# Two moves on TensorE and a change of engine in the last stage of a fused attention, mixture and recurrence kernel

**Profile.** How to read it: one execution, slowest core, us unless ns; L and a number is a source line. 1 busy time by engine, 2 the same in 40 slices (tenths; PEclk the granted TensorE clock), 3 DMA queues, 4 the chain that set the end, 5 groups by cost and what they waited for, 6 DMA issues and landing times.

```text
span 1413.1 us, 37484 instructions
## 1 busy us (share of the span) xinstructions
PE 1365.8 (97%) x13436; PEld 1169.6 (83%) x13436; DVE 931.2 (66%) x2179; ACT 715.4 (51%) x1712; POOL 617.1 (44%) x1152
## 2 busy tenths in 40 slices
PE   7999999999999999999999999989999999999995
PEld 6888888788988888888888899767878788887875
DVE  5888888474455555555555522476888888888763
ACT  4666666214444444444444342344566556666653
POOL 3655665233212121212121111656677777776443
PEclk9999999999999999999999999999999999999998
DMA  5433434352111111111111132621211221111000
GB/s 163 126 114 117 126 113 128 118 181 68 42 46 42 42 50 42 39 42 47 42 42 50 39 99 81 183 59 46 62 46 55 61 61 55 47 58 47 9 10 31
DMA packets 88725, 99.93 MB, mean 71 GB/s; under 512 B 12576, under 2 KB 75808, under 8 KB 88544
## 3 DMA queue, kind: packets, MB, share of 16 engines
q1 hardware_dynamic: 80928, 78.92, 18.0%
q0 software_dynamic: 6240, 17.05, 4.1%
q10 hardware_dynamic: 1376, 1.57, 0.3%
HBM read 63.68 MB, written 33.82 MB: 69 GB/s over the span
## 4 chain that ended last, share of the span: by engine, by line
PE 87%; ACT 4%; issue 4%; DVE 3%; POOL 1%; DVEq 0%; another core or an unknown queue 0%; DMA 0%; POOLq 0%; ACTq 0%; SPq 0%
PE wa_Y L1202 11%; PE wa_P L1060 11%; PE wa_qv L1060 6%; PE la_G L1527 4%; PE wa_xk L1060 4%; PE la_E L1654 3%; PE wa_Y L450 2%; PE la_E L1766 2%; PE wa_S L1089 2%; PE wa_xk L501 2%; PE la_O L1527 2%; PE wa_S L437 2%; PE wa_qv L510 2%; PE wa_Z L475 2%; PE wa_qv L513 2%
## 5 line engine op out<-in xcount | busy, mean ns | idle before, releaser
L1024 POOL COPY slot_idx<-source 128x1 int32<-128x1 int32 x58 | 22.1, 380 | 390.0 <-PE wa_Z L1193 374.9
L1060 PE MATMUL wa_P<-ex_xT,lane_w 128*128 128x128 f32 x1440 | 170.7, 275 | 0.0
L1202 PE MATMUL wa_Y<-w,ex_gT 128*128 x720 | 166.2, 380 | 1.3 <-DVE ex_gT L1274 1.0
L1060 PEld LDWEIGHTS wa_P<-ex_xT,lane_w 128*128 128x128 f32 x1440 | 165.7, 192 | 0.2 <-issue 0.2
L1202 PEld LDWEIGHTS wa_Y<-w,ex_gT 128*128 128x128 f32 x720 | 132.1, 190 | 18.7 <-issue 3.0
L1060 PEld LDWEIGHTS wa_qv<-ex_xT,lane_w 128*128 128x128 f32 x720 | 90.6, 191 | 17.9 <-issue 17.4
L1060 PE MATMUL wa_qv<-ex_xT,lane_w 128*128 128x128 f32 x720 | 103.6, 280 | 0.0
L1272 DVE TENSOR_TENSOR ex_gT<-ex_gT,wa_xk 128x256 f32<-128x256 f32 x60 | 25.0, 417 | 103.5 <-ACT ex_gT L1234 103.5
L1232 ACT ACTIVATE ex_gT<-wa_qv 128x256 f32<-128x256 f32 x60 | 23.1, 384 | 138.1 <-PE wa_qv L1060 138.0
L2123 POOL DMA_INDIRECT la_a<-yg,place x64 | 70.0, 1093 | 44.3 <-DMA yg<-ex_yo 17.6
L1346 POOL TENSOR_TENSOR la_ln_rs<-la_ln_ve,consts 128x1 f32<-128x1 f32 x128 | 83.7, 654 | 10.7
(11 more groups left out here) (330 smaller groups left out, 3536.1 us busy)
## 6 DMA issues: line engine op xcount, KB each, us to landing
yg<-ex_yo SPq DMA_DIRECT2D x60, 128.0 KB, 1.7
w<-in_w SPq DMA_DIRECT2D x16, 384.0 KB
w<-in_w SPq DMA_DIRECT2D x16, 352.0 KB, 3.1
w<-in_w SPq DMA_DIRECT2D x16, 320.0 KB, 4.1
wa_xa<-in_x SPq DMA_DIRECT2D x32, 128.0 KB, 2.1
x<-wa_xo SPq DMA_DIRECT2D x32, 128.0 KB, 1.7
xn<-wa_xn SPq DMA_DIRECT2D x32, 128.0 KB, 1.9
xn1T<-wa_x1T SPq DMA_DIRECT2D x32, 128.0 KB, 2.2
```

The source lines that it names most:

```text
L1060: o = e.matmul(out, lane_w[:, i % 2, k, at:at + P], B[i % 2]["xT"][:, k, :], start=(k == 0), stop=(k == KC - 1))
L1202: o = e.matmul(yb[:, 0:C], gT[:, k, :], w2[:, bass.ds(KF * y + k, 1), :], start=(k == 0), stop=(k == KF - 1))
```

**Old kernel.**

- median of 3 runs: 1414.19 us
- the profiled execution: 1414.88 us, span 1413.1 us
- TensorE (PE) busy: 1365.8 us, 97%
- VectorE (DVE) busy: 931.2 us, 66%
- ScalarE (ACT) busy: 715.4 us, 51%
- GpSimd (POOL) busy: 617.1 us, 44%
- mean granted TensorE clock: 0.994

**Task.**

```
f1: window attention (16 heads, windows of 64)
f2: mixture of 8 experts, the best 2 a token, plus a shared expert: silu(t @ a) * (t @ c) @ b
f3: linear attention with rotated keys and queries, causal, no softmax; out = (att @ Wo) * sigmoid(x @ G1 @ G2); norm; gamma, beta
f4: two recurrent steps (the first axis of x, of length 2, is time), for 2048 rows of 256:
    ft = sigmoid(xt @ wf.T + c @ uf.T + bf);  it = sigmoid(xt @ wi.T + c @ ui.T + bi)
    gt = tanh(xt @ wc.T + c @ uc.T + bc);     c = ft * c + it * gt
    h  = tanh(xt @ wo.T + c_final @ uo.T + bo)
```

**Change tried.** It has three parts, all in the last stage.

1. In odd steps up to s = 34 (13 steps) the tile's own share of the forget product (`wf`) stands ahead of the wait for c1, and the state's share (`uf`) behind it.
2. The rank 16 transpose stands ahead of the shared units instead of behind them. Both occur in one step for s = 4 to 8 (tiles 0 to 4).
3. The output norm of pairs 12, 13 and 14 (ON_ACT = 12) is done by VectorE in one `tensor_scalar` a tile, (h - mean) * hrs, instead of by ScalarE; GpSimd no longer makes `hnm` for them. VectorE's place for it is behind its work on the state of tile s-10.

```diff
         DRAIN = NT + 5
+        ON_ACT = (DRAIN - 13) // 2
...
-                for j in late(s):
-                    if s >= 1:
-                        late_units(e, j)
                 for i in tile(s, 4, NT):
                     e.wait_ge(S["hg"], i + 1)
                     e.wait_ge(S["v"], i + 1)
                     e.transpose(bE[:, 1, 2 * C - P:2 * C], B[i % 2]["hg"][:], ident).then_inc(S["hTp"], 1)
+                for j in late(s):
+                    if s >= 1:
+                        late_units(e, j)
...
                     elif t % 2:
+                        gate_part(e, t, ((0, "f"),), bG, 0, False)
                         e.wait_ge(S["cc"], t)
-                        gate(e, t, ((0, "f"),), bG, 0)
+                        gate_part(e, t, ((0, "f"),), bG, 0, True)
...
                 for u in pair(s, 13):
-                    if u == PAIRS - 1:
-                        p = H[u % 2]
-                        e.wait_ge(S["rsh"], 4 * u + 2)
-                        for q in range(2):
+                    p = H[u % 2]
+                    if u >= ON_ACT:
+                        e.wait_ge(S["rsh"], 2 * ON_ACT + 2 * u + 2)
+                    for q in range(2):
+                        if ON_ACT <= u < PAIRS - 1:
+                            o = e.tensor_scalar(p["h"][:, q], p["h"][:, q], p["hmv"][:, q, 0:1], p["hrs"][:, q:q + 1],
+                                                ALU.subtract, ALU.mult)
+                        elif u == PAIRS - 1:
                             e.wait_ge(S["hc"], 1)
...
+                    if ON_ACT <= u < PAIRS - 1:
+                        o.then_inc(S["aph"], 1)
...
                 for u in pair(s, 13):
-                    if u < PAIRS - 1:
+                    if u < ON_ACT:
                         output_norm(e, u)
...
-                    e.wait_ge(S["rsh"], 4 * u + 1)
+                    e.wait_ge(S["rsh"], 2 * min(u, ON_ACT) + 2 * u + 1)
...
-                    if u < PAIRS - 1:
+                    if u < ON_ACT:
                         e.wait_ge(S["rsh"], 4 * u + 2)
```

**Estimate beforehand.** TensorE was taken to bound the kernel, with 87% of the chain of waits. Gains of 6.4 + 1.1 + 2.9 = 10.4 us against the median of 1414.19 gave 1403.8 us, range 1401.0 to 1408.8.

**Outcome.** Faster: a run takes 0.79% less time than it did.

The changed kernel takes 1403.2 us (median of 4 runs, 1401.73 to 1403.39), the kernel before beside it 1413.84 us (median of 4); the ratio is 0.9921, 95% interval 0.9904 to 0.9938, which is a gain of 8.8 to 13.6 us. The prediction was 1403.8 us, so it met the median to 0.6 us, and the measured gain of 10.6 us stands against a sum of 10.4. Its parts were less exact than that, as the experiments show. The profiled execution took 1403.39 us (span 1401.6).

A forecast was written before the change was run, and what follows sets the result against it.

The forecast's parts named there:

- The ten waits of the list: Last stage: TensorE's forget product waits ten times for VectorE's state; removing 0.64 us each was to gain 6.4 us.
- some 0.3 us: Odd steps: margin by which the state would be ready before TensorE asks for it, so the wait goes whole.
- that rival: Head of the next step: TensorE waits for VectorE's mask products instead, 0.39 in ten steps, 3.9 us back, 1407.7; chance 0.12.
- The pause in step 4: Tile 0's step: TensorE waits 1.35 us more for ScalarE's copies of v; energies 0.8 us late, a loss of 0.8.
- kT can come earlier by as much as ScalarE was idle just before it: Steps 5 to 8: 0.27 us in the first, 0.54 in the last; 1.6 us over four steps, 1.5 taken.
- First effect: Drain, tile 29: w no longer waits behind ScalarE's output norm; its transpose starts at 1373.55 instead of 1376.23, 2.7 us earlier.
- Second: Drain, tile 30: GpSimd's sum xo starts at 1374.0 instead of 1374.51; the transpose of w comes 2.9 us earlier.
- Third: Drain, tile 31: pair 13's norm no longer stands before w; TensorE's 0.53 us wait goes, making the gain 3.4 us.
- The low clock's 0.9 us: Drain: eight matmul instructions took 1.92 us at low clock, 1.06 later; this gain was left out against TensorE's new waits.
- from there sum, statistics, factor and `w` run as before: Drain, tile 30: after GpSimd's earlier xo the chain keeps its times, w ending near 1377.65.
- a norm over 0.62 us: Drain: VectorE's two normalisation instructions taking longer than 0.62 us would show the forecast wrong.
- the hold that the sum feared: Drain, pair 12: VectorE goes first and blocks GpSimd, xo up to 0.6 us late; part 3 gives 2.8, not 3.4.

The follow-up runs named there:

- part 1 alone: The kernel before with only the tile's own forget product moved ahead of the wait for the state: 1407.84 us against 1413.47.
- the changed kernel again: The unaltered changed kernel, run and traced once more on another chip: 1402.47 us against 1416.64 for the kernel before, ratio 0.9902.
- the three parts alone: Three kernels, each the kernel before with one part of the change: 1407.84, 1412.72 and 1412.73 us for parts 1, 2 and 3, against 1413.47.
- the trace of part 2: Trace of the kernel before with only the rank 16 transpose moved ahead of the shared units: 1412.72 us against 1413.47.

**Why the prediction was right, and where it was not.**

**Part 1** (6.4 us predicted, 6.8 measured in the steps). The ten waits of the list gave 9 x 0.64 + 0.57 = 6.3 us. The step "the three other odd steps have at most small waits and I count nothing" was 0.4 short. The spare time of "some 0.3 us" was right in size: the state is 0.45 us ahead of its first reader, and with half the shift 0.14 us is lost. No wait of L1655 for la_em came in its place, so that rival did not happen; the run with all pairs on VectorE shows what it needs.

**Part 2** (1.1 predicted, 2.0 measured). The changed kernel with the low stretch stands at -2.76 in step 12, the one with pair 12 on ScalarE at -2.62, part 1 alone at -0.71: part 2 is 1.9 to 2.05 us. The pause in step 4 was right (+0.8 predicted, 0.64 to 0.74 measured). The mis-sized term is the gain of steps 5 to 8: 1.9 predicted, 2.6 measured (from +0.74 to -2.02, less the 0.13 that kernels without part 2 show there too). The step that failed is "kT can come earlier by as much as ScalarE was idle just before it". It counted one engine's idle time next to one copy, and passed over a wait that stood in the list of before: four times L1745 for la_y, 2.7 us. The late copy hT held a longer row. Before, step 5:

```profile
917.76 0.27 ACT L2069 COPY la_hT<-la_E 128x128 f32<-128x128 f32 x1 [2.86 <-PE la_E L1703]
...
918.43 0.48 ACT L1966 ACTIVATE la_fg<-la_G 128x384 f32<-128x384 f32 x1
...
918.94 0.56 DVE L1888 TENSOR_TENSOR la_fg<-la_fg,la_H 128x384 f32<-128x384 f32 x1 [2.03 <-ACT la_fg L1966]
...
919.41 0.42 DVE L1893 TENSOR_TENSOR la_y<-la_E,la_gt 128x256 f32<-128x256 f32 x1
...
919.97 0.63 PE L1745 MATMUL la_E<-consts,la_kr 128*128 128x128 f32 x4 [0.52 <-DVE la_y L1893]
...
921.37 1.17 PE L1766 MATMUL la_E<-la_qT,la_kT 32*128 32x128 f32 x32 [0.55 <-ACT la_kT L2002]
```

Copy hT, norm xn, silu, VectorE's product fg, y, transposes of kr: each was released by the last or stood behind it on its engine. TensorE stood twice, 0.52 + 0.55 us; now it stands once, 0.88. In the last of these steps the two were 1.00 and 0.33 and are now one of 0.67. In sum TensorE waited 3.0 for kT, 2.7 for y, 1.5 for em and 0.4 for hT; it is 4.4, 1.1 for v and 1.1 for em now. That is 1.0 us less idle time in the brackets; the other 1.0 I put down to the refilling behind the five waits that went (four for y, one for em), as with the state's, where 0.64 was lost for a bracket of 0.41; this is argued, not shown by a run of its own.

**Part 3** (2.9 predicted, 2.76 measured, alone and together). First effect: the transpose of tile 29's w comes 2.63 us earlier within the drain (11.37 of shift less the 8.74 that the drain started with); predicted 2.7. Second: tile 30's, 2.47; predicted 2.9. Third: tile 31's, 3.11; predicted 3.4. The step "TensorE waits about 1 us of this in two new, shorter waits" held: 0.62 for wT and 0.51 for the next w, 1.13 in all; the 0.66 for w itself is what is left of the 3.30. The low clock's 0.9 us came back as well (1.06 for 1.92), so that its leaving out against the new waits was sound to 0.3 us. That both halves of the edit count, ScalarE's and GpSimd's, one can read from the run that changed ScalarE's order only, where GpSimd's shift holds the copy up by 1.05 us and the norm itself by 1.09; no run took away one half alone. That pair 12 carries 2.35 of the 2.76 is shown by the run with `ON_ACT = 13`.

The step of this part that failed is "from there sum, statistics, factor and `w` run as before". In the kernel before, VectorE stood idle when GpSimd's sum for tile 30 ended (1374.51 + 0.73 = 1375.24) and took its statistics 0.03 us later:

```profile
1375.27 0.43 DVE L1333 BATCH_NORM_STATS2 la_ln_st<-la_xo 128x6 f32<-128x256 f32 x1 [3.53 <-POOL la_xo L2131]
```

Now the sum ends at 1365.18 + 0.72 = 1365.90 and the statistics start at 1366.30, 0.40 us later, because the two new instructions of L1863 (1365.25 + 1.13 = 1366.38) stand ahead of them in VectorE's order. At the 0.73 us that they take alone they would have ended near 1365.98 (an estimate from these rows), so the delay is nearly all what VectorE lost in its meeting with xo. It is so in all nine traces with pair 12 on VectorE (0.39 or 0.40) and in none of the five without it (0.03). The forecast let the norm cost nothing as VectorE was idle; but the same pow releases it and, a moment later, the work on the path. This is most of the 0.43 that the second effect (2.47) lacks to 2.9.

On the meeting of the engines the row decides: L1863 takes 1.13 us for two beside GpSimd's xo and 0.73 with nothing beside it, and xo, which began 0.07 us earlier (1365.18 against 1365.25), took 0.72. So GpSimd went first and VectorE lost the 0.40. The forecast had named a norm over 0.62 us as a sign of being wrong; it came, but not by the hold that the sum feared (VectorE first, GpSimd up to 0.6 us late). The Trainium skill, SBUF — State Buffer, in "Who interferes with whom", says that the first to start blocks the other. In who was slowed the trace agrees with that rule; but xo ran for another 0.65 us behind the start of L1863 and only 0.40 was lost, so that a block for the whole of it is not what the times show.

Behind the third effect another 0.35 us goes (3.11 to 2.76), of which the bracket at 1379.70 has 0.17: TensorE waits for the copy wT of tile 31. So the 2.9 was met in part by luck: it charged up to 0.6 us for GpSimd held by VectorE, which did not occur, and left out the 0.4 us for VectorE held by GpSimd ahead of the statistics, and the 0.35 at the end.

**The sum.** 6.8 + 2.0 + 2.8 = 11.6 us; the two traces with equal low stretches (before and the changed kernel again) give 11.80 from step 4 to the end. The median of the runs gave 10.6 at first and 14.2 on another chip (1416.64 to 1402.47). The medians of the three parts alone sum to 7.1 us, less than any of these; the number of low stretches a run has may be the reason, which is not shown. That 10.4 met 10.6 to 0.2 us is partly luck: each part was right in kind, the whole 1.2 to 1.4 us too small by the traces, and the medians are uncertain by more than that.

**What to carry to other kernels.**

Read the whole list of the bottleneck's waits before costing an edit: one late copy can stand behind several of them, and the gain of making it early is the sum over its row of successors, not one engine's idle time. When work is taken off an engine in front of a critical instruction, look also at what stands behind that instruction: a new order alone moved 3.30 us from w to a wait of 2.76 for its copy. And where the work goes to an idle engine, ask what else the same signal releases there: the norm on VectorE, itself slowed by GpSimd's sum, held up the statistics behind it by 0.4 us. Where an edit pays a pause in its first round (here 0.7 us on v), look for work that can be split around it; that, and a third of a later product put into a remaining wait, gave 2.5 us more than the change. Not tried: the gate product (L1726) ahead of the shared units, which might start ScalarE's gt, qT and kT earlier.

**What the runs showed of the hardware that was not expected.**

TensorE's clock fell to 1.2 GHz for 3.4 us, in some traces for 6.8, at places that differ between executions of one program. Of 14 traces, 10 have such a stretch between 962 and 976 us, 4 have it at about 275 us, 3 at about 16 us, and the two traces of the changed kernel differ in it (at 16 us in the one, at 967 in the other). Near 970 us one of 3.4 us costs 1.5 to 1.7 us (-13.28 against -11.80 at the end; -3.73 against -2.13 at step 10), and one of 6.8 us another 1.3 (-13.05 against -14.39 at the end). The early ones explain most of the different starts of step 4: the seven traces that have one start it between 900.0 and 900.7 us, the seven others between 897.5 and 898.9. Windows of 2 us in the trace of before, in and ahead of the stretch:

```profile
968.00:970.00 2.00, 2.00 (x15) 1.65 (x15) 1.31 (x5) 0.00 (x0) 1.58 (x5) 0.90 0.00 0
970.00:972.00 2.00, 2.00 (x4) 0.79 (x3) 0.07 (x1) 0.00 (x0) 1.94 (x3) 0.50 0.00 0
```

TensorE had not been idle there: in the 2.6 us ahead of step 9 it ran 24 matmul instructions of one column each (L1786 after, on the given state c0), which the profile counts as busy like any other. The clock falls between 0.8 us ahead of step 9's first product and 1.4 us behind it, in the ten traces in which it does. In the drain the fall came within waits of 2.76 and 3.30 us or up to 0.5 us behind them, and in none of the traces behind waits under 1.2 us there. Elsewhere short waits were enough: in the trace of part 2, TensorE waited 0.96, 0.58 and 0.41 us between 271.7 and 274.7, and the clock fell at 274.9. The Trainium skill, TensorE: Matmul & The Clock Gate, in "Part 1: The HAM clock gate", states that what watches TensorE runs free of the kernel's start, so that the place of a change varies. The two traces of the changed kernel agree with that. That the one-column products are what lets the clock fall near 970 us was not tested.

The second is small: the cost of a wait for the state was 1.6 times its bracket (0.64 for 0.41), and with half of the own products ahead a step still lost 0.14 us and showed no bracket at all. The list of waits leaves such losses out.
